# Weight loads issued from ScalarE's queue, and unit 0's row sums moved ahead of a scaling

### What is the reference?

```python
# x (64, 128, 512), cond (64, 128), norm_w (512, 128), up_w (4096, 512), down_w (512, 2048)
scale = cond @ norm_w.T + 1.0
ms = jnp.mean(x * x, axis=-1, keepdims=True)
h = x * (scale[:, None, :] * jax.lax.rsqrt(ms + EPS))
u = h @ up_w.T
val, gate = jnp.split(u, 2, axis=-1)
h = val * jax.nn.gelu(gate, approximate=False)
hq = act_quant(h)          # per token: round(h * 127 / max|h|), clipped, scaled back
wq = weight_quant(down_w)  # ternary: round(w / mean|w|), clipped to -1..1, scaled back
return hq @ wq.T + x
```

### What does the change do?

The issue of the weight loads is taken out of SyncE's program and put into ScalarE's, directly behind `gelu1`, whose wait for p3_ready serves the load too. The load for the unit after the next is issued there, into the slot of the unit that has just ended. In the first group the units 6 and 7 issue the first two loads, each behind a wait for the slot's stores. At the start of the program the two row sums of unit 0's weights move ahead of ScalarE's wait for the second pair's rstd and of the scaling of that pair.

```diff
@@ SyncE
-            def load_weights(n, u):
-
-                sp.wait_ge(p3_ready, n)
-                sp.dma_start(wslot((u + 1) % 2), ws_dram[(u + 1) % NU]).then_inc(ws_loaded[(u + 1) % 2], 16)
-
@@ SyncE, first group
-                if c == 7:
-                    sp.wait_ge(ws_stored[0], 8 * NU)
-                    load_weights(NU - 1, NU - 1)
...
-            sp.wait_ge(ws_stored[1], 8 * NU)
-
             def units(g, par, more):
-                n = g * NU
                 for u in range(NU):
-                    if more or u < NU - 1:
-                        load_weights(n + u, u)
...
             for u in range(NU):
-                load_weights(NU + u, u)
@@ ScalarE
+            def load_weights(u):
+
+                act.dma_start(wslot(u % 2), ws_dram[(u + 2) % NU]).then_inc(ws_loaded[u % 2], 16)
+
@@ ScalarE, start
                     square(2 * p + half, 2 * p + half, xres[:, p, half, :])
+                if p == 1:
+                    sum_rows(0, 0)
+                    sum_rows(0, 1)
                 act.wait_ge(rstd_ready, 2 * p + 2)
...
-            sum_rows(0, 0)
-            sum_rows(0, 1)
             act.wait_ge(winv_ready, 1)
@@ ScalarE, first group
                 gelu1(0, c)
+                if c >= 6:
+                    act.wait_ge(ws_stored[c % 2], 8 * NU)
+                    load_weights(c)
@@ ScalarE, later groups
                     gelu1(g, u)
+                    if more or u < NU - 2:
+                        load_weights(u)
```

### Where does the old version spend its time?

How to read it: one execution, slowest core, us unless ns; L and a number is a source line. 1 busy time by engine, 2 the same in 40 slices (tenths; PEclk the granted TensorE clock), 3 DMA queues, 4 the chain that set the end, 5 groups by cost and what they waited for, 6 DMA issues and landing times.

```text
span 1508.8 us, 30635 instructions
## 1 busy us (share of the span) xinstructions
PE 1456.6 (97%) x12164; PEld 1198.3 (79%) x12164; DVE 1000.3 (66%) x1349; ACT 708.1 (47%) x1158; POOL 330.1 (22%) x388
## 2 busy tenths in 40 slices
PE   6887999999999999999999999999999999999997
PEld 4776887878788787878878788887878878787883
DVE  6777875666667575766657667656666757676566
ACT  6777653535445353544435345343544535354342
POOL 3674121222211122221121212112221112222000
PEclk9999999999999999999999999999999999999999
DMA  5587777656565765557566565655556576555623
GB/s 152 188 259 238 217 184 206 186 147 186 156 214 185 195 192 148 179 160 221 166 182 178 152 216 156 196 185 148 185 155 215 185 198 194 144 180 166 192 106 84
DMA packets 175540, 271.42 MB, mean 180 GB/s; under 512 B 125248, under 2 KB 125824, under 8 KB 158400
## 3 DMA queue, kind: packets, MB, share of 16 engines
q1 hardware_dynamic: 174816, 269.39, 59.7%
q10 hardware_dynamic: 608, 0.30, 0.1%
HBM read 212.63 MB, written 27.39 MB: 159 GB/s over the span
## 4 chain that ended last, share of the span: by engine, by line
issue 66%; POOL 16%; PE 14%; DVE 1%; DMA 1%; ACT 1%; SPq 0%; POOLq 0%; DVEq 0%
PE banks L1250 11%; POOL xs L532 3%; PE banks L1391 3%; POOL ssum L524 2%; POOL ssum L526 2%; POOL ssum L516 1%; POOL rstd L483 1%; POOL xs L522 1%; POOL stage L490 1%; POOL ssum L517 1%; POOL tmpw L497 1%; POOL tmpw L507 1%; POOL stage L501 1%; POOL tmpw L504 1%; POOL xs L519 1%
## 5 line engine op out<-in xcount | busy, mean ns | idle before, releaser
L1250 PE MATMUL banks<-hT,wwin 128*128 128x256 f16 x7680 | 868.2, 273 | 29.1 <-DMA wwin<-ws_scratch 12.7
L1250 PEld LDWEIGHTS banks<-hT,wwin 128*128 128x128 f16 x7680 | 750.5, 98 | 124.2 <-DMA wwin<-ws_scratch 15.6
L1250 PE MATMUL banks<-hT,wres 128*128 128x256 f16 x3072 | 357.4, 273 | 2.2 <-DVE wres L892 2.0
L1250 PEld LDWEIGHTS banks<-hT,wres 128*128 128x128 f16 x3072 | 300.5, 98 | 40.3 <-DVE hT L1045 2.3
L913 DVE TENSOR_TENSOR tcd<-banks,tcd 128x512 f32<-128x512 f32 x128 | 88.5, 691 | 230.9 <-PE banks L1250 230.9
L1391 PE MATMUL banks<-tern,q 128*128 128x512 bf16 x960 | 214.5, 379 | 0.0
L943 DVE TENSOR_TENSOR runmax<-tcd,runmax 128x1024 f32<-128x1024 f32 x112 | 141.1, 1260 | 101.2 <-ACT tcd L657 101.2
L631 ACT COPY ta<-banks 128x512 f32<-128x512 f32 x128 | 75.0, 586 | 216.3 <-PE banks L1250 216.3
L1391 PEld LDWEIGHTS banks<-tern,q 128*128 128x128 bf16 x960 | 93.8, 98 | 103.5
L666 ACT ACTIVATE tcd<-tcd,unscale 128x512 f32<-128x512 f32 x128 | 92.5, 723 | 134.1 <-DVE tcd L913 132.7
L952 DVE TENSOR_TENSOR h<-h,banks 128x1024 f32<-128x1024 f32 x128 | 154.7, 1210 | 0.0
(11 more groups left out here) (120 smaller groups left out, 856.3 us busy)
## 6 DMA issues: line engine op xcount, KB each, us to landing
wwin<-ws_scratch SPq DMA_DIRECT2D x120, 1280.0 KB, 5.7
xres<-in_x_dram SPq DMA_DIRECT2D x68, 256.0 KB, 7.0
out_dram<-xres SPq DMA_DIRECT2D x128, 128.0 KB, 2.4
xin<-in_x_dram SPq DMA_DIRECT2D x60, 256.0 KB, 4.0
ws_scratch<-wwin SPq DMA_DIRECT2D x8, 1280.0 KB, 6.3
stage<-in_L_cond_up_w_dram SPq DMA_DIRECT2D x16, 512.0 KB, 4.7
sc<-scale_scratch SPq DMA_DIRECT2D x60, 128.0 KB, 3.8
q<-in_L_cond_down_w_dram SPq DMA_DIRECT2D x2, 1024.0 KB, 7.8
```

Of the source, the lines that this page charges most:

```text
L1250: last = pe.matmul(ps[:, jj * TH:(jj + 1) * TH], wtile(u, w, w_part, jj, k), hT[:, par, a, a_part, k, :], start=fresh and first, stop=jj = ...
```

### How long did it take before?

| | before |
|---|---|
| timed, median of 3 | 1501.91 us |
| the profiled execution: time, span | 1510.98 us, 1508.8 us |
| PE busy | 1456.6 us (97%) |
| DVE busy | 1000.3 us (66%) |
| ACT busy | 708.1 us (47%) |
| POOL busy | 330.1 us (22%) |
| loads of streamed weights: number, KB each, median to landing | 120, 1280.0 KB, 5.7 us |
| bytes read from and written to HBM | 212.63 MB, 27.39 MB |

### What was predicted before the run?

TensorE, busy 97% of the span, was taken to set the time behind the first group. Sum: 1501.9 - 1.6 (start) - 8.3 (weight waits) + 0.5 (ScalarE) = 1492.5 us, range 1487 to 1499.

### Did it help?

The edit hardly moved the run time (-0.36%).

The changed kernel takes 1496.21 us (median of 22 executions, 1492.08 to 1503.35), the kernel before beside it 1501.93 us (22 executions, 1496.16 to 1510.88). The ratio is 0.9964 with a 95% interval of 0.9951 to 0.9977: 5.7 us by the medians, about 3.5 to 7.4 us by the interval.

The account below looks back on a forecast made before the run.

Parts of the forecast that it names:

- The mechanism: Groups behind the first: weight loads issued behind GELU leave about 4 us earlier, covering TensorE's longest wait of 3.0 us.
- The term that was mis-sized: Groups behind the first: earlier weight loads save 8.3 of TensorE's 12.7 us of waits for streamed weights.
- its other reason: Streamed weights: some loads still land late beside x on another queue, so only 8.3 of 12.7 us is taken.
- The charge of 0.5 us for ScalarE: Around the end of the first group, where ScalarE is late already: issuing loads there adds 0.5 us.
- A step that was wrong without harm: Weight loads already on time: they leave about 0.8 us later, with several microseconds to spare.
- The start: Program start: row sums fill ScalarE's wait for rstd; the weight scale and all behind come about 1.6 us earlier.
- The way to the other side: Each of 120 units: a 1.54 us ScalarE issue exceeds slack by some 0.4 us, about 1540 us; slower had 0.06.

### Why was the prediction right, and its largest term too large?

The direction and the range held: 1492.5 us was forecast, in a range of 1487 to 1499, and 1496.21 us was measured, 5.7 us below before instead of 9.4.

- **The mechanism was right.** The prediction said that TensorE waits for streamed weights because SyncE issues one load of each group late, behind a transpose and the loads of x, and that an earlier issue covers these waits. With the loads on ScalarE the wait is gone (0 instead of 12.7 us in the two profiles). Two experiments fix the cause. With SyncE's order alone changed, so that this load goes ahead of the loads of x and nothing moves to ScalarE, the waits went too and the kernel took 1495.65 us, ratio 0.9953 (0.9936 to 0.997). With this one load issued a stage later from ScalarE, 10.5 us of waits came back in 12 places and the kernel took 1508.97 us. Three profiles of kernels with the weights on SyncE in the old order fit them: at 1510.98, 1500.88 and 1497.6 us, they come to 1494 to 1496 us when their waits for weights (12.7, 5.3 and 4.0 us), the slower clock behind waits and the different start of the third are set off. The main cause of the gain is thus the moment at which the load leaves, 11.6 us ahead of its use for 7.0, and not the engine or the queue.
- **The term that was mis-sized** is the 8.3 us taken out of 12.7 us of waits. With SyncE's order alone changed, taking the waits out brought 6.1 us by the medians (4.5 to 9.6 us by the interval), and with the loads alone on ScalarE 4.6 us. The 12.7 us are what one profiled execution held, at 1510.98 us; the kernel before then took 1496.16 to 1510.88 us in 22 executions, and two more profiles with the old order held 5.3 and 4.0 us. The prediction saw that this execution was 9 us above the timed ones, which was a good reason to take less; its other reason, that some loads would still land late beside x, didn't come, as no wait for weights was left. With 1.6 us at the start, some 7.7 us were there to be had by the medians.
- **The change gave some of it back, probably.** Of those 7.7 us, 5.7 were measured (3.5 to 7.4 by the interval). The charge of 0.5 us for ScalarE, around the end of the first group, was set at the right place for the wrong reason: an issue takes 0.331 us and runs beside the GELU, and the idle time before the next copy stayed 0.62 us. What the move does bring is a new neighbour. 28 of 60 transposes of x now have a weight load issued within 0.5 us of them and land in 7.2 to 11.1 us, where 3.7 to 5.1 us were usual, and ScalarE's waits for transposes grew from 18.7 to 68.4 us. TensorE pays little or nothing of that in the later groups: it waits for ScalarE once, 1.0 us, behind a late load of x. At the end of the first group it can pay more: the first weight load used to leave 4.1 us behind a transpose that ScalarE waits for, and now leaves 1 to 2 us behind it. In one trace that transpose then took 7.8 us instead of 3.7, TensorE waited 5.5 us, and its next 60 matmuls took 8.69 us instead of 6.71; in two others, 1.1 and 1.9 us behind, it took 3.8 and 3.7 us. The one was of a kernel that differs from the changed one only later on, and its three excesses against the trace of the changed kernel (4.9 us of wait, 2.0 and 1.25 us of slower matmuls behind it) make 8 us, about the distance from the bulk of the changed kernel's executions (1492 to 1498 us) to four of its 22 (1502.2 to 1503.4 us, at a granted clock of 0.993 to 0.994). With that load moved behind the transpose the kernel took 1494.90 us beside 1503.61, and none of 6 executions was above 1497. No trace of one of those four was at hand, so that they are this collision is likely, not shown. Nor are they the whole shortfall: without them the median of the other 18 is 1495.73 us, only 0.5 us lower, and the other 1.5 us stay open, within the noise of these medians. With the weight loads alone on ScalarE three of 12 executions lay 8 to 14 us above the median of the rest, the longest of them more than one such collision gives.
- **A step that was wrong without harm**: a load that was on time was said to leave 0.8 us later, behind the GELU. The trace shows issue and GELU starting together, at 457.35 us.
- **The start** went as forecast: 1.6 us were expected, the first product came 1.6 us earlier in the mean of the traces (1.4 to 1.9 us), and with the row sums alone the kernel took 1500.70 us for 1501.79, ratio 0.9987 (0.9974 to 1.0), which agrees without proving it.
- **The way to the other side**, an issue that holds ScalarE for 1.54 us, did not come: the longest of 120 took 0.390 us.

The Trainium skill says in "DMA: Bandwidth & Descriptors", section "Issuing engines are not separate DMA queues", that transfers started by different engines run on the same DMA engines and interleave, and that another issuer saves only the time to initiate them, which is usually small beside the transfer. The runs agree on the first part: a changed order on SyncE alone gave as much as the move, and a late load on ScalarE's queue still took 9.1 us beside the loads of x. The time to initiate wasn't small here: in the trace of before, SyncE took 4.8 us to issue the transpose and the loads of x ahead of a weight load that lands in 5.7 us, and that is what the move saved.

### What carries over to other kernels?

When a streamed load is late, look first at what its issuer does before it: moving the load ahead of others in the same program brought as much here as another engine's queue did, and left the transposes alone. A wait of a few microseconds in one profile is a draw, not a constant; look at the spread of the times, and at a second profile, before pricing it. When loads move to an earlier moment, check what else is in flight then, and put those that someone waits for soonest first.

### What was not expected of the hardware?

- A short wait of TensorE may cost more than itself: behind waits of 2.01 and 2.81 us the 60 matmuls of a unit took 8.39 us instead of 6.72, at a mean granted clock of 0.85 in the 5 us around the first; behind a wait of 5.51 us, 8.69 us at 0.76. It isn't the length of the wait alone: behind one of 2.95 us, at 209.10 us of the trace of before, they took 6.72 us at a granted clock of 1.00, and so they did behind all waits for weights up to 1.9 us. A wait of 2.09 us for ScalarE in the first group was followed by 12 matmuls in 1.47 us in one trace of the kernel before and in 2.44 us in the other (granted clock 1.00 and 0.55). What else decides stays open.
- A transpose of x and a weight load of 1280 KB issued on another queue within 0.5 us of it slow the transpose: 28 such transposes landed in 7.2 to 11.1 us, where 3.7 to 5.1 us were usual without; 14 of them landed in 4.2 to 5.3 us again when that load was issued some 4 us later. With the load 1.9 us behind it, one took 3.7 us; 1.1 us behind, one took 3.8 and one 7.8 us.
- A DMA issue on ScalarE starts together with the activation ahead of it in the program and took 0.331 us, without making the next activation later.
- A small step of VectorE (128x4, the scales of the tokens) took 0.17 us on average in the four traces with the weight loads on SyncE and 0.74 to 0.76 us in the four with them on ScalarE, which is most of VectorE's 9 to 11 us of added busy time. TensorE's matmuls wait for none of it in these traces; the cause stays open.
